# A heads load behind a stacking DMA, a projection tile parted around the values, and a weight split behind the mixes

### What does this kernel compute?

```python
q, k, v = layernorm(x) @ Wq, ctx @ Wk, ctx @ Wv          # 16 heads of 64
scores  = q @ k.T / 8, masked where |i - j| > 128
x       = x + tanh(g_xattn) * ((softmax(scores) @ v) @ Wo)
h       = layernorm(x); prev = h shifted by one token
r       = sigmoid((mu_r * h + (1 - mu_r) * prev) @ W_r.T)
kk      = square(relu((mu_k * h + (1 - mu_k) * prev) @ W_k.T))
out     = x + tanh(g_ffn) * r * (kk @ W_v.T)
```

### Which lines change?

Three movements; no matmul and no transfer is added or taken away. In the sync engine's queue the load of the heads tile (0, 1) goes from ahead of the copies `double_k(14)` and `stack_q(15)` to behind them. The second half of the projection of tile (0, 3), four pairs, is parted: pairs 4 and 5 go ahead of the last two value products, pairs 6 and 7 stay behind them; the low part of a heads tile now starts on the loaded pairs before the kept ones are ready. The split of the weight chunk `("mr", 3)` goes behind the four k mixes on ScalarE and behind four shifts on GpSimd.

```diff
     return ([turn[0], ("proj", 0, 2, 1), turn[1]] + early + [("proj", 0, 3, 0), turn[2], ("norm", 0, 0), ("norm", 0, 1),
-            value[0], value[1], ("heads", 1, 0), ("proj", 0, 3, 1), ("heads", 1, 1)] + late)
+            ("proj", 0, 3, 2), value[0], value[1], ("heads", 1, 0), ("proj", 0, 3, 3), ("heads", 1, 1)] + late)
...
+PROJECTED = {None: range(PAIRS), 0: range(PAIRS // 2), 1: range(PAIRS // 2, PAIRS),
+             2: range(PAIRS // 2, PAIRS - 2), 3: range(PAIRS - 2, PAIRS)}
...
                 if s == LAST - 2:
                     load_heads(0, 0)
-                    load_heads(0, 1)
                 if s < LAST:
                     double_k(s + 1)
...
                 if s + 2 <= LAST:
                     stack_q(s + 2)
+                if s == LAST - 2:
+                    load_heads(0, 1)
...
-                for i in {None: range(PAIRS), 0: range(PAIRS // 2), 1: range(PAIRS // 2, PAIRS)}[half]:
+                for i in PROJECTED[half]:
...
-            for chunk in AFTER_STEPS[:2]:
-                chunk_hi(chunk)
+            chunk_hi(AFTER_STEPS[0])
             for t in range(2, TILES):
                 turned_xn(0, t)
             heads_hi_part(1, 2)
             for m in range(TILES):
                 mix_hi_part(0, m)
+            chunk_hi(AFTER_STEPS[1])
...
             def heads_lo_part(b, t):
-                dve.wait_ge(heads_hi, 2 * (TILES * b + t + 1))
+                dve.wait_ge(heads_hi, 2 * (TILES * b + t) + 1)
                 hi, lo = (heads_p[:, t % 2, a, :, :] for a in (HI, LO))
                 far = PAIRS - KEPT
                 dve.tensor_tensor(lo[:, 0:far, :], heads_raw[:, t % 2, :, :], hi[:, 0:far, :].bitcast(F32), ALU.subtract)
+                dve.wait_ge(heads_hi, 2 * (TILES * b + t + 1))
                 dve.tensor_tensor(lo[:, far:, :], heads_kept[b][:, :, t * P:(t + 1) * P], hi[:, far:, :].bitcast(F32),
...
-            for chunk in AFTER_STEPS[:2]:
-                chunk_lo(chunk)
+            chunk_lo(AFTER_STEPS[0])
             pool.wait_ge(small_done, 3)
             for m in range(TILES):
                 shift(0, m)
+            chunk_lo(AFTER_STEPS[1])
             ln_rstd(1, 0, ln_step2, rstd_ready2)
```

More of the change, by code:

```diff
@@ L649, in project_out @@
                 n = TILES * b + t
-                if half != 1:
+                if half in (None, 0):
                     pe.wait_ge(heads_lo, n + 1)
@@ L662, in project_out @@
                                          start=i == 0 and (a, c) == (HI, HI), stop=i == PAIRS - 1 and (a, c) == (LO, HI))
-                if half != 0:
+                if PROJECTED[half][-1] == PAIRS - 1:
                     last.then_inc(proj_full, 1)
@@ L1068, in _ @@
                     normalise(*what)
-                elif kind == "proj" and what[2] != 0:
+                elif kind == "proj" and what[2] in (1, 3):
                     residual(*what[:2])
@@ L1187, in _ @@
                     ln_rstd(*what, ln_step, rstd_ready)
-                elif kind == "proj" and what[2] != 0 and what[1] > 0:
+                elif kind == "proj" and what[2] in (1, 3) and what[1] > 0:
                     ln_rstd(0, what[1] - 1, ln_step2, rstd_ready2)
```

### What does the profiler show before the change?

How to read it: one execution, slowest core, us unless ns; L and a number is a source line. 1 busy time by engine, 2 the same in 40 slices (tenths; PEclk the granted TensorE clock), 3 DMA queues, 4 the chain that set the end, 5 groups by cost and what they waited for, 6 DMA issues and landing times.

```text
span 383.3 us, 6233 instructions; the slowest of 8 cores (380.9 to 383.3 us)
## 1 busy us (share of the span) xinstructions
PE 369.9 (97%) x1974; PEld 315.9 (82%) x1974; DVE 279.0 (73%) x685; ACT 235.3 (61%) x563; POOL 158.9 (41%) x220
## 2 busy tenths in 40 slices
PE   6799999999999999999999999899999999999996
PEld 4577887998989988888889988777877888888885
DVE  4686867877897779456388778775879997589514
ACT  4454467888788886565478887885755343733410
POOL 1342224365436553503224654685646636161000
PEclk9899999999999999999999999999999999999999
DMA  7964543446654566233335457555166100002002
GB/s 176 311 170 107 129 92 88 110 103 175 165 124 128 163 166 168 57 79 84 83 74 128 122 146 188 136 158 152 27 211 199 58 2 27 2 0 82 29 0 109
DMA packets 29423, 43.40 MB, mean 113 GB/s; under 512 B 4176, under 2 KB 10576, under 8 KB 29392
## 3 DMA queue, kind: packets, MB, share of 16 engines
q1 hardware_dynamic: 29392, 43.01, 42.3%
HBM read 20.98 MB, written 5.24 MB: 68 GB/s over the span
## 4 chain that ended last, share of the span: by engine, by line
PE 81%; DVE 7%; ACT 3%; DMA 3%; POOL 3%; issue 2%; SPq 1%; DVEq 0%; POOLq 0%
PE job L574 18%; PE job L661 11%; PE score L669 9%; PE out L669 8%; PE job L588 8%; PE out L643 8%; PE tr L620 7%; PE score L606 4%; PE score L609 4%; PE out L588 2%; DMA first_stage<-wv 2%; DVE probs L957 2%; ACT probs L802 1%; DVE pT L970 1%; PE tr L681 1%
## 5 line engine op out<-in xcount | busy, mean ns | idle before, releaser
L1154 POOL TENSOR_SCALAR probs<-probs,inv_sums 128x256 f32<-128x256 f32 (+1 forms) x128 | 67.8, 544 | 121.1 <-DVE inv_sums L964 121.1
L802 ACT ACTIVATE probs<-probs,neg_max 128x256 f32<-128x256 f32 (+1 forms) x128 | 70.8, 558 | 15.9 <-DVE neg_max L957 15.6
L970 DVE TENSOR_TENSOR pT<-tr,pT 128x512 fp32r<-128x512 f32 (+1 forms) x96 | 53.1, 594 | 10.0 <-ACT pT L814 8.6
L957 DVE CUSTOM_DVE_ANT_0 probs<-score,band 128x256 f32<-128x256 f32 (+1 forms) x128 | 57.1, 482 | 3.1 <-PE score L609 2.4
L814 ACT ACTIVATE pT<-tr 128x512 fp32r<-128x512 f32 (+1 forms) x96 | 45.1, 520 | 17.7 <-PE tr L620 17.3
L574 PE MATMUL job<-ctxT,wqk 128*128 128x512 f32 x192 | 53.5, 414 | 1.6 <-DVE xT L932 0.5
L574 PE MATMUL job<-xT,wqk 128*128 128x512 f32 x180 | 47.2, 399 | 0.0
L643 PE MATMUL out<-pT,v 128*128 128x256 f32 (+3 forms) x256 | 42.4, 308 | 0.8 <-issue 0.8
L620 PE MATMUL tr<-ident,probs 128*128 128x128 f32 x320 | 43.1, 273 | 0.0
L574 PEld LDWEIGHTS job<-ctxT,wqk 128*128 128x128 f32 x192 | 34.3, 192 | 9.5 <-DVE ctxT L921 1.1
L643 PEld LDWEIGHTS out<-pT,v 128*128 128x128 f32 (+1 forms) x256 | 36.1, 161 | 3.7 <-issue 1.0
(11 more groups left out here) (134 smaller groups left out, 630.5 us busy)
## 6 DMA issues: line engine op xcount, KB each, us to landing
k_twice<-k_hi SPq DMA_DIRECT2D x64, 128.0 KB, 3.3
q_stack<-q_parts SPq DMA_DIRECT2D x64, 128.0 KB, 2.3
heads<-out_sb SPq DMA_DIRECT2D x12, 256.0 KB, 4.2
heads_raw<-heads SPq DMA_DIRECT2D x8, 384.0 KB, 5.3
ring<-wk SPq DMA_DIRECT2D x9, 256.0 KB, 4.6
ring<-wq SPq DMA_DIRECT2D x9, 256.0 KB, 3.1
x<-x SPq DMA_DIRECT2D x8, 256.0 KB, 7.9
ring<-wo SPq DMA_DIRECT2D x8, 256.0 KB, 3.6
```

Of the source, the lines that this page charges most:

```text
L802: act.activation(probs[:, h, score_span(i)], probs[:, h, score_span(i)], ACT.Exp, bias=neg_max[:, c:c + 1], scale=-1.0, accum_out=sums[:, ...
L957: nc.vector.tensor_tensor_reduce(out=probs[:, h, score_span(i)], in0=score_ps[h][:, 0:n], in1=band[:, at_key:at_key + n], scale=-(HEAD ** ...
L970: dve.tensor_tensor(pT[:, h, LO, first:first + n, :], tr_ps[h][:, 0:n * P].rearrange("p (n m) -> p n m", m=P), pT[:, h, HI, first:first + ...
L1154: pool.tensor_scalar(probs[:, h, score_span(i)], probs[:, h, score_span(i)], inv_sums[:, c:c + 1], 1.0, ALU.mult, ALU.mult).then_inc(norme ...
```

### What were the times without the change?

| | before |
|---|---|
| median of 3 runs, us | 385.75 (385.56 to 387.16) |
| the profiled execution's own time, us | 385.75 |
| its span on the slowest core (core 0), us | 383.3 |
| spans of the 8 cores, us | 380.9 to 383.3 |
| mean granted TensorE clock, cores | 0.994 to 1.0 of full |
| TensorE matmul busy (PE), us | 369.9 (97%) |
| VectorE (DVE) / ScalarE (ACT) / GpSimd (POOL) busy, us | 279.0 / 235.3 / 158.9 |

### What did the forecast say?

TensorE was taken to bound the touched stretch, so only closed idle time on the core ending last counts: 385.75 - 0.8 - 0.7 = 384.25, so 384.2 us, range 382.9 to 385.5.

### Faster or slower?

The edit hardly moved the run time (-0.3%).

| | before | after |
|---|---|---|
| median, us (21 runs each) | 386.23 | 385.04 |
| ratio to before, 95% interval | | 0.997 (0.996 to 0.9979) |
| the profiled execution's own time, us | 385.75 | 385.16 |
| its span on the slowest core, us | 383.3 (core 0) | 382.7 (core 7) |

The change gains 1.2 us; the interval is 0.8 to 1.5 us.

A forecast was written before the change was run, and what follows sets the result against it.

The forecast's parts named there:

- 0.8 us for the gap: TensorE before the last values: six ready matmuls, work of 1.4 us, fill the wait completely; 0.8 us gained.
- The heads load would hardly count: First scores of step 14: late keys cost core 0 1.2 us, hardly counting in the slowest core's time.
- the load would then land near the moment ScalarE wants it: The moved load of heads tile (0, 1): its landing may cost ScalarE a few tenths.
- The late weight split would free the normalisations, for up to 0.7 us: GpSimd leaves the ports while VectorE normalises (two normalisations, 2.95 us); the transposes' wait shrinks by up to 0.7 us.
- The wait of the transposes would go altogether: TensorE's 0.7 us wait at the transposes, read as the normalisations', should go with the earlier projection: up to 0.7 us.
- The r mixes behind the split would cost nothing in the likeliest case: Last heads tile's low part had 0.5 us to spare before its projection; nothing charged for mixes standing behind the split.

The follow-up runs named there:

- the kernel with the projection alone: The kernel before with only the fourth tile's projection parted around the last values and the low part of a heads tile starting early: 385.55 us against 386.22, ratio 0.9978.

### Why was the prediction right in sum and wrong in one step?

The main cause of the gain is the parted projection of the fourth tile. TensorE stood 0.8 us before the last value products on every core. The profile books this wait to no engine; the timeline of core 0 of the kernel before shows that the last transposed probabilities were still being copied by ScalarE and split by VectorE:

```profile
282.22 0.66 ACT L814 ACTIVATE pT<-tr 128x256 fp32r<-128x256 f32 x2 [1.29 <-PE tr L620]
282.63 0.76 DVE L970 TENSOR_TENSOR pT<-tr,pT 128x256 fp32r<-128x256 f32 x2 [1.08 <-ACT pT L814]
283.16 2.57 PE L643 MATMUL out<-pT,v 128*128 128x256 f32 x16 [0.76 <-issue]
```

Six matmuls that were ready now run there. With the parting and the early low part alone the kernel took 385.55 us against 386.22 (ratio 0.9978), and the stretch around it, from VectorE's addition of the first entry's third projected tile to that of the second entry's first, fell from 17.36 to 16.40 us, the whole of what the full change shows there (16.39). The prediction said 0.8 us for the gap, and the parting without the early low part gave 0.78. That these agree is in part luck: in that run the gap of 0.8 us was gone, a later wait of TensorE fell by 0.4 us, and a new one of 0.4 us, for the low part of the second entry's first tile, took this back.

**The heads load would hardly count: right.** The prediction took the wait of 1.2 us at the first scores of step 14, booked to the query copies, to be one for late key copies. With the load out of their way those copies land in a median of about 4 us instead of 6, and the wait is gone from all cores that had it (four of eight, 0.3 to 1.2 us). On core 0 the query copies of that step were issued from 226.9 to 231.9 us and landed in at most 2.4 us, while the scores started at 244.06 us; they stand ahead of the load in both kernels, so the keys were what was late. The prediction also said that the load would then land near the moment ScalarE wants it, at a few tenths. That was too little: four of eight cores of the changed kernel waited 0.5 to 2.0 us, and on one of them TensorE stood 1.7 us at the first scores of step 15, though by VectorE's first residual that core had lost only 0.3 us on the median core. Moved alone, the load was worth nothing (386.46 us against 386.22, ratio 1.0002). All these copies go through one queue of the sync engine, and the order of issue decides who lands late. The Trainium skill, in "DMA: Bandwidth & Descriptors", section "Queues, rings and completion order", says that each DMA engine consumes descriptors in ring order; the trace agrees, with keys on core 0 at 6.2 us behind the moved load and 3.7 us ahead of it.

**The late weight split would free the normalisations, for up to 0.7 us: wrong.** This is the step that failed. The prediction saw two normalisations take 2.95 us beside three weight splits on GpSimd and credited the one that moves. But the moved split was the last of the three, as core 0 of the kernel before shows:

```profile
292.81 4.12 POOL L1135 TENSOR_TENSOR mix_wr<-ring,mix_wr 128x512 fp32r<-128x512 f32 x3
```

Three splits filled 292.81 to 296.93 us, so the last began at about 295.6 us, and the normalisations ended at 295.79 us. After the change they still take 2.96 us, and with only this split moved the kernel took 386.50 us against 386.22 (ratio 1.0001), with the wait unchanged at 0.7 us. The collision itself is real: with a second split moved as well, the normalisations fell to 2.0 us and the wait vanished (384.91 us, ratio 0.9952). So the diagnosis named the right engine and the wrong instructions; the start times in the timeline would have shown it. The Trainium skill, in "SBUF — State Buffer", section "Terms", says of the port pair that VectorE and GpSimd share that it is an exclusive lock held for a whole instruction, the loser fully blocking. The trace agrees in the main: each split beside the pair of normalisations adds about 1.0 us to it, most of the split's own 1.29 us but not all.

**The wait of the transposes would go altogether: half wrong.** It fell from 0.7 to 0.4 us on seven cores of eight, and not by the split: the kernel with the projection alone has the same 0.4 us. By the timelines VectorE comes to the normalisations about 0.3 us earlier relative to TensorE; on core 0 the low part of the tile just before them took 1.09 us, in both these kernels, where it had taken 1.83 us beside a split on GpSimd. So 0.3 us of the 0.7 us credited to the split did come, but by luck, from another of the three movements.

**The r mixes behind the split would cost nothing in the likeliest case: right, but narrowly.** The r mixes are the inputs of the gate's product, and the low part of the last heads tile follows them on VectorE. On core 0 it was ready 0.5 us ahead of its projection before and is ready 1.5 us ahead now. The split had no part in that: moved alone it left 0.07 us (318.17 to 318.24 us) and made the stretch between the second entry's first and last residual 0.1 us longer, while the early low part alone gave 1.9 us of room.

The sum was 0.8 + 0.7 = 1.5 us. The runs show 0.97 us in the stretch and 1.2 us (0.8 to 1.5) in the time. The forecast of 384.2 us came out 0.8 us too low: 0.5 us because it leaned on a time before of 385.75 us, which more runs put at 386.23, and 0.3 us because of the gain. The measured 385.04 us lies in the range of 382.9 to 385.5, and in the class given the most weight, within half a per cent.

### What carries over to other kernels?

Where the slowest core changes from run to run, count the waits that all cores share and be wary of one that only some have: the 0.8 us on eight cores was worth its size, the 1.2 us on one core nothing. When two engines collide, list which instructions of the one overlap which of the other by start time before moving any; a sum of durations side by side does not say which one holds the other up. After a gap on the bottleneck is filled, look for the next thing that engine reaches too early, as the low part of the heads tile here.

### What did the runs show of the hardware?

The price of the collision can be counted. Two normalisations of 128x512 float32 took 0.99 us with no GpSimd split beside them, 2.00 us with one and 2.96 us with two. The first case is core 7 of the kernel with the projection alone, where a weight landed late:

```profile
291.48 0.99 DVE L1016 TENSOR_SCALAR xn<-x,mean_var,rstd 128x512 f32<-128x512 f32 x2
292.94 1.28 POOL L1138 TENSOR_TENSOR mix_wr<-ring,mix_wr 128x512 fp32r<-128x512 f32 x1 [1.46 <-ACT mix_wr L790]
...
294.56 2.55 POOL L1138 TENSOR_TENSOR mix_wr<-ring,mix_wr 128x512 fp32r<-128x512 f32 x2 [0.35 <-ACT mix_wr L790]
...
306.38 5.74 PE L671 MATMUL score<-mix_kT,mix_wk 128*128 128x512 f32 x24 [0.37 <-DVE mix_kT L1032]
```

On that core the splits ran on to 297.11 us and TensorE then waited 0.37 us for the mixes. There a later last split could help; no run isolates it.

Most of the difference between cores arises before the change acts. In the profile after, the last queries were copied between 237.57 us (core 0, granted clock 1.0, span 380.4) and 240.00 us (core 7, granted clock 0.995, span 382.7), and from there to the end these two cores took 142.8 and 142.7 us. A microsecond on one core's path is therefore often hidden behind another core that had simply come later.
